# Half-filled contraction chunks of two neighbouring expert tiles share one slot of TensorE

## What was changed

The rests, the last 64 rows of the contraction, leave the resident w2 and the tile's `inter`. The rest of an even tile is written to partitions 0 to 63 of `rests`, that of an odd tile to partitions 64 to 127, and the 64 rows of w2 that belong to it are loaded for each tile into the same partitions of `w2r_sb`. Each tile keeps three full chunks; after the odd tile the two rests of the pair are added. Even tiles use the old result bank, odd tiles the first columns of the bank that holds the transposed values and the attention projection. ScalarE takes results and GpSimd scatters them in pairs. The projection, the masking of values and the value transpose change their places in the step, with waits for the shared bank.

```diff
+        w2r_sb = sb("w2r_sb", [P, TILES // 2, D])
-        inter = sb("inter", [P, 2, ESTRIDE])
+        inter = sb("inter", [P, 2, FULL])
+        rests = sb("rests", [P, TILES // 2, P])
+        def y_of(i):
+            return vp_bank[:, 0:D] if i % 2 else y_bank[:, 0:D]
+
+        def half_rows(i):
+            return slice(REST, P) if i % 2 else slice(0, REST)
...
-            def load_weights(n, p):
+            def load_weights(n, p, t):
...
                 sp.dma_start(w13_sb[:, p, :], w13[ds(row, P), :]).then_inc(weights_in[p], 16)
+                if some(3 * n + p - t % 2 - 4):
+                    sp.wait_ge(y_psum, 3 * n + p - t % 2 - 4)
+                sp.dma_start(w2r_sb[half_rows(t), t // 2, :], w2r[ds(row, REST), :]).then_inc(w2r_in[t // 2], 16)
... GpSimd
-                    if m is not None and some(TILES * m + i):
+                    if m is not None and i % 2 == 0 and some(TILES * m + i):
+                        scatter_y(TILES * m + i - 2)
                         scatter_y(TILES * m + i - 1)
... VectorE
+                rows = half_rows(i)
                 dve.wait_ge(h3_psum, j + 1)
                 dve.wait_ge(silu_ready, j + 1)
+                if some(j - i % 2 - 4):
+                    dve.wait_ge(y_psum, j - i % 2 - 4)
+                nc.vector.tensor_tensor(rests[rows, i // 2, :], h1_bank[i % 3][REST:P, FULL:ESTRIDE],
+                                        act1[REST:P, p, FULL:ESTRIDE], ALU.mult).then_inc(rest_ready, 1)
                 if some(j - 1):
-                    dve.wait_ge(y_psum, j - 1)
-                nc.vector.tensor_tensor(inter[REST:P, p, FULL:ESTRIDE], h1_bank[i % 3][REST:P, FULL:ESTRIDE],
-                                        act1[REST:P, p, FULL:ESTRIDE], ALU.mult).then_inc(rest_ready, 1)
+                    dve.wait_ge(main_psum, j - 1)
...
+                values(k, p)
                 gate(k, 1)
+                values_T(k + 1)
                 choose(k, 0)
-                values(k, p)
                 value_steps(k, p)
...
-                values_T(k + 1)
                 gate(k, 3)
... ScalarE
             def products(m, i):
-                if some(TILES * m + i + 1):
+                j = TILES * m + i
+                if i % 2 == 1 and some(j + 1):
+                    take_y(m, i - 1)
+                    take_y(m, i)
+                if isinstance(j, int) and j == USED - 1:
                     take_y(m, i)
... TensorE
+                if some(b - 1) and (not isinstance(b, int) or b <= MSTEPS):
+                    pe.wait_ge(y_ready, TILES * (b - 1))
...
                 pe.wait_ge(inter_ready, j + 1)
-                if some(j):
-                    pe.wait_ge(y_ready, j)
-                for c in range(EC):
-                    last = nc.tensor.matmul(y_bank[:, 0:D], inter[:, p, c * P:(c + 1) * P], w2_sb[:, ds(at + c * P, P)],
-                                            start=(c == 0), stop=(c == EC - 1))
-                last.then_inc(y_psum, 1)
+                if some(j - 1):
+                    pe.wait_ge(y_ready, j - 1)
+                if i == 1:
+                    pe.wait_ge(vt_ready, m + 2)
+                if i == -1 and some(m - 2):
+                    pe.wait_ge(x1_ready, m - 2)
+                for c in range(EC - 1):
+                    last = nc.tensor.matmul(y_of(i), inter[:, p, c * P:(c + 1) * P], w2_sb[:, ds(at + c * P, P)],
+                                            start=(c == 0), stop=False)
+                last.then_inc(main_psum, 1)
+
+            def down_rest(m, i, tiles):
+                pair = i // 2 % (TILES // 2)
+                pe.wait_ge(w2r_in[pair], 32 * (m + i // 2 // (TILES // 2)) + 16 * tiles)
+                for t in range(i, i + tiles):
+                    rows = half_rows(t)
+                    nc.tensor.matmul(y_of(t), rests[rows, pair, :], w2r_sb[rows, pair, :], start=False, stop=True).then_inc(y_psum, 1)
...
                 tile_up(k, 4)
-                if exists(k - 2):
-                    project(k - 2, k + 2)
                 tile_down(k, 3)
...
                 tile_up(k, 5)
+                if exists(k - 2):
+                    pe.wait_ge(y_ready, TILES * k + 4)
+                    project(k - 2, k + 2)
                 tile_down(k, 4)
```

More of the change, by code:

```diff
@@ L81, in tiles_of, with layer @@
     return range(4 * i, 4 * i + 4) if i < 7 else range(2 * i + 14, 2 * i + 16)
-def layer(nc, x, xt, wqkv, bqkv, wo, bo, g1, b1, g2, b2, wf1, bf1, wf2, bf2, gate, w13, w2,
+def layer(nc, x, xt, wqkv, bqkv, wo, bo, g1, b1, g2, b2, wf1, bf1, wf2, bf2, gate, w13, w2, w2r,
           ident, center, cosf, sinf, older, newer, qmask, vmask, tri, rev, tilegrid, places, column, xn, ys, turned, out):
@@ L128, in layer @@
         place_id = sb("place_id", [P, CHUNK], F16)
-        spare_hot = sb("spare_hot", [P, P * CHUNK // 2])
+        spare_hot = w2_sb[:, E * FULL:E * FULL + P * CHUNK // 2]
+        w2r_sb = sb("w2r_sb", [P, TILES // 2, D])
         hothi = sb("hothi", [P, 2, SLOT_TILES, CHUNK], F16)
@@ L235, in layer @@
         small_in, x_in, weights_in = sem("small_in"), [sem(f"x_in{i}") for i in range(GROUPS_A)], [sem(f"weights_in{i}") for i in range(3)]
-        w2_in = sem("w2_in")
+        w2_in, w2r_in = sem("w2_in"), [sem(f"w2r_in{i}") for i in range(TILES // 2)]
         xT_in, late_in = [sem(f"xT_in{i}") for i in range(GROUPS_A)], sem("late_in")
@@ L246, in layer @@
         qkv_kept = sem("qkv_kept")
-        bo_added, bf2_added, inter_cleared = sem("bo_added"), sem("bf2_added"), sem("inter_cleared")
+        bo_added, bf2_added, main_psum = sem("bo_added"), sem("bf2_added"), sem("main_psum")
         gate_psum, gate_ready, wc_psum, wc_ready, qkv_psum = sem("gate_psum"), sem("gate_ready"), sem("wc_psum"), sem("wc_ready"), sem("qkv_psum")
@@ L342, in _ @@
                 sp.dma_start(dst, src).then_inc(small_in, 16)
-            sp.dma_start(w2_sb, w2).then_inc(w2_in, 16)
+            sp.dma_start(w2_sb[:, 0:E * FULL], w2).then_inc(w2_in, 16)
             xnv = xn.rearrange("(t p) d -> p t d", p=P)
@@ L354, in load_weights @@
                 sp.dma_start(w13_sb[:, p, :], w13[ds(row, P), :]).then_inc(weights_in[p], 16)
+                if some(3 * n + p - t % 2 - 4):
+                    sp.wait_ge(y_psum, 3 * n + p - t % 2 - 4)
+                sp.dma_start(w2r_sb[half_rows(t), t // 2, :], w2r[ds(row, REST), :]).then_inc(w2r_in[t // 2], 16)
             sp.wait_ge(experts_ready, 1)
-            load_weights(0, 0)
+            load_weights(0, 0, 0)
             sp.wait_ge(slots_in[0], 16)
             for p in range(1, 3):
-                load_weights(0, p)
+                load_weights(0, p, p)
             late = [(bo_sb, bo), (wo_sb, wo), (bf2_sb, bf2), (wf1_sb, wf1), (wf2_sb, wf2.rearrange("p (c d) -> p c d", c=FC))]
@@ L376, in step @@
                 for i in range(tiles):
-                    load_weights(2 * m + i // 3 + 1, i % 3)
+                    load_weights(2 * m + i // 3 + 1, i % 3, (i + 3) % TILES)
                     if isinstance(m, int) and m == 0 and i >= 1:
@@ L425, in _ @@
             nc.gpsimd.memset(nhalf_sb, -0.5).then_inc(pool_consts, 1)
-            nc.gpsimd.memset(inter[:, :, FULL:ESTRIDE], 0.0).then_inc(inter_cleared, 1)
             nc.gpsimd.memset(neg_sb, NEG)
@@ L493, in step @@
                         gather_x(TILES * m + i + 3)
-                    if m is not None and some(TILES * m + i):
+                    if m is not None and i % 2 == 0 and some(TILES * m + i):
+                        scatter_y(TILES * m + i - 2)
                         scatter_y(TILES * m + i - 1)
+                    if m is not None and TILES * m + i == USED:
+                        scatter_y(USED - 1)
                     if i == 0 and exists(k - 3):
@@ L618, in _ @@
             nc.vector.tensor_scalar(te_row, tef, float(P), None, ALU.mult)
-            nc.vector.tensor_scalar(te, tef, float(ESTRIDE), None, ALU.mult).then_inc(experts_ready, 1)
+            nc.vector.tensor_scalar(te, tef, float(FULL), None, ALU.mult).then_inc(experts_ready, 1)
             def at(c):
@@ L822, in gated @@
                 j = TILES * m + i
+                rows = half_rows(i)
                 dve.wait_ge(h3_psum, j + 1)
                 dve.wait_ge(silu_ready, j + 1)
+                if some(j - i % 2 - 4):
+                    dve.wait_ge(y_psum, j - i % 2 - 4)
+                nc.vector.tensor_tensor(rests[rows, i // 2, :], h1_bank[i % 3][REST:P, FULL:ESTRIDE],
+                                        act1[REST:P, p, FULL:ESTRIDE], ALU.mult).then_inc(rest_ready, 1)
                 if some(j - 1):
-                    dve.wait_ge(y_psum, j - 1)
-                nc.vector.tensor_tensor(inter[REST:P, p, FULL:ESTRIDE], h1_bank[i % 3][REST:P, FULL:ESTRIDE],
-                                        act1[REST:P, p, FULL:ESTRIDE], ALU.mult).then_inc(rest_ready, 1)
+                    dve.wait_ge(main_psum, j - 1)
                 if within(j + 1):
                     dve.wait_ge(xsT_ready, j + 2)
```

(33 more changed lines are left out.)

## The program it belongs to

```python
# x: 4096 tokens x 128; w1, w3: (8, 448, 128); w2: (8, 128, 448)
x = L0_attn_x
xn = _layernorm(x, axis=-1)
x = x + attention_block(xn) + experts(xn)      # as written in _L0_attn_ref and _L0_ffn_ref
...
h1 = jnp.einsum('th,efh->tef', x, w1)
h3 = jnp.einsum('th,efh->tef', x, w3)
inter = jax.nn.silu(h1) * h3 * g[:, :, None]   # g: weights of the two experts, else 0
y = jnp.einsum('tef,ehf->th', inter, w2)
```

## Baseline

| | before |
|---|---|
| median of 3 runs | 419.03 us (418.04 to 419.55) |
| profiled execution: time, span of the trace | 419.84 us, 418.0 us |
| mean granted TensorE clock | 0.966 |
| TensorE busy (share of the span) | 382.1 us (91%) |
| VectorE busy | 361.5 us (86%) |
| ScalarE busy | 278.2 us (67%) |
| GpSimd busy | 194.1 us (46%) |
| HBM read, written | 51.44 MB, 10.81 MB |

### Its profile

One profiled execution on the slowest core, in us unless ns is written; L12 is line 12 of the kernel. 1 busy time (PEld: TensorE's weight loads), 2 busy tenths in 40 slices (PEclk: granted clock), 3 DMA queues, 4 the chain that ended last, 5 costly groups with the idle time before them and its releaser, 6 DMA issues.

```text
span 418.0 us, 11800 instructions
## 1 busy us (share of the span) xinstructions
PE 382.1 (91%) x3655; PEld 345.8 (83%) x3656; DVE 361.5 (86%) x964; ACT 278.2 (67%) x689; POOL 194.1 (46%) x222
## 2 busy tenths in 40 slices
PE   4999499599999999999999999999998988797886
PEld 4989389499899999999999999899985766574765
DVE  3688957788999999999999999998999789977977
ACT  2599067857677777777777777767778575655423
POOL 4459415346566566666676666666732000000020
PEclk9999569979999999999999999999999999998999
DMA  8982256536565666566565656656521711223132
GB/s 252 261 292 76 82 159 199 193 87 193 145 190 176 173 184 183 182 176 184 179 187 169 186 174 183 177 159 194 161 61 24 206 25 52 59 82 89 25 103 75
DMA packets 59459, 62.26 MB, mean 149 GB/s; under 512 B 23198, under 2 KB 46626, under 8 KB 59296
## 3 DMA queue, kind: packets, MB, share of 16 engines
q1 hardware_dynamic: 53728, 52.69, 43.4%
q0 software_dynamic: 4544, 8.86, 7.0%
q10 hardware_dynamic: 1152, 0.27, 0.3%
HBM read 51.44 MB, written 10.81 MB: 149 GB/s over the span
## 4 chain that ended last, share of the span: by engine, by line
PE 72%; DVE 18%; issue 5%; ACT 3%; DMA 1%; DVEq 0%; ACTq 0%
PE bank L1371 17%; PE bank L1388 15%; PE bank L1378 11%; PE bank L1301 7%; PE bank L1337 4%; PE bank L1414 3%; PE bank L1402 3%; DVE rsum L790 2%; DVE x_sb L859 2%; PE bank L1362 2%; PE bank L1224 2%; PE bank L1352 1%; DVE pT L766 1%; PE bank L1232 1%; PE bank L1246 1%
## 5 line engine op out<-in xcount | busy, mean ns | idle before, releaser
L486 POOL DMA_INDIRECT scratch_ys<-ysb,pair x71 | 75.1, 1058 | 82.8 <-ACT ysb L1115 67.5
L479 POOL DMA_INDIRECT xsb<-scratch_xn,token x71 | 76.8, 1082 | 29.4 <-issue 17.6
L1371 PE MATMUL bank<-xsT,w_sb 128*128 128x128 f32 x568 | 80.2, 285 | 5.5 <-ACT xsT L1109 5.5
L1388 PE MATMUL bank<-w_sb,inter 128*128 x568 | 76.9, 279 | 1.8 <-issue 0.6
L1371 PEld LDWEIGHTS bank<-xsT,w_sb 128*128 128x128 f32 x568 | 70.6, 195 | 9.4 <-ACT xsT L1109 6.0
L1388 PEld LDWEIGHTS bank<-w_sb,inter 128*128 128x128 f32 x568 | 69.9, 194 | 3.5 <-issue 3.1
L1378 PE MATMUL bank<-xsT,w_sb 128*128 128x128 f32 x426 | 60.6, 280 | 0.9 <-ACT act L1102 0.9
L1378 PEld LDWEIGHTS bank<-xsT,w_sb 128*128 128x128 f32 x426 | 54.6, 196 | 1.2 <-ACT act L1102 1.1
L1101 ACT ACTIVATE act<-bank 64x128 f32<-64x128 f32 x71 | 19.1, 269 | 39.8 <-PE bank L1371 37.7
L1301 PEld LDWEIGHTS bank<-kT,qbd 64*128 64x128 f32 x512 | 32.0, 192 | 13.4 <-DVE S L746 7.3
L1301 PE MATMUL bank<-kT,qbd 64*128 64x128 f32 x512 | 38.3, 290 | 5.3 <-DVE S L746 5.3
(11 more groups left out here) (183 smaller groups left out, 791.5 us busy)
## 6 DMA issues: line engine op xcount, KB each, us to landing
w_sb<-in_w SPq DMA_DIRECT2D x71, 448.0 KB
w_sb<-scratch_ys SPq DMA_DIRECT2D x16, 256.0 KB, 4.0
xT<-in_xt SPq DMA_DIRECT2D x8, 256.0 KB, 6.2
x_sb<-in_x SPq DMA_DIRECT2D x8, 256.0 KB, 6.8
w_sb<-in_w SPq DMA_DIRECT2D x1, 2048.0 KB, 9.4
scratch_xn<-xn_sb SPq DMA_DIRECT2D x8, 256.0 KB, 5.5
scratch_turned<-on SPq DMA_DIRECT2D x15, 128.0 KB
outT<-scratch_turned SPq DMA_DIRECT2D x60, 32.0 KB
```

The source lines that it names most:

```text
L479: nc.gpsimd.indirect_dma_start(xsb[:, j % 3, :], None, xn, bass.IndirectOffsetOnAxis(ap=token[:, j:j + 1], axis=0)).then_inc(slots_in[j % ...
L486: nc.gpsimd.indirect_dma_start(ys, bass.IndirectOffsetOnAxis(ap=pair[:, j:j + 1], axis=0), ysb[:, j % 3, :], None, bounds_check=2 * NTOK - ...
L1371: last = nc.tensor.matmul(h1_bank[i % 3][:, c * P:(c + 1) * P], w13_sb[:, i % 3, c * P:(c + 1) * P], xsT[:, p, :], start=True, stop=True)
L1388: last = nc.tensor.matmul(y_bank[:, 0:D], inter[:, p, c * P:(c + 1) * P], w2_sb[:, ds(at + c * P, P)], start=(c == 0), stop=(c == EC - 1))
```

## Forecast, written ahead of the run

The prediction took TensorE to bound the kernel where the change acts. Rest pairs save 6.1 us, stalls take back 1.5 us, leaving 4.6 us: 414.4 us, 8 in 10 between 411.3 and 418.6 us.

## On the chip

Slower: a run takes 1.7% more time than it did.

The changed kernel takes 426.25 us (median of 10 runs, 424.4 to 427.53), the kernel before 419.01 us beside it. The ratio is 1.017, 95% interval 1.0144 to 1.0196: slower by 7.2 us.

A forecast was written before the change was run, and what follows sets the result against it.

The forecast's parts named there:

- The engine that bounds: Between 150 and 200 us TensorE is busy all 50.00 us, VectorE 47.38 us, so time off TensorE there shortens the kernel.
- The price of a pair of rests: Down product: four 64-row records at 0.068 us cost 0.27 us instead of 0.44 us, 6.1 us over 35 pairs.
- the pairwise hand-over: Result banks passed in pairs between ScalarE and TensorE, named only as part of the way to a slower end, 422 us.
- The wait for the value transpose: Odd down products wait for the value transpose, moved up behind the second gate; VectorE would not stand still for head transposes.
- the 1.5 us that I had taken off: Allowance for some stalls, as VectorE's idle time falls from 2.6 to about 1.3 us in 50; subtracted from 6.1 us.
- The way to a slower end: VectorE, with pairwise bank hand-overs, stops TensorE once a step, about 0.25 us beyond the saving: 422 us; slower 0.12.

## Afterwards

### Why the prediction was wrong

The forecast was 414.4 us (411.3 to 418.6) with 0.77 for faster; measured were 426.25 us against 419.01 us.

- **The engine that bounds was right.** The forecast took TensorE for the engine whose time is the kernel's, as it had been busy for all of 150 to 200 us. Time off its work was to shorten the kernel and time that it waits to lengthen it; both showed in the steps.
- **The price of a pair of rests was wrong.** I took 0.068 us a record from scores that run sixteen records in two row groups in a row, so 0.27 us a pair against 0.44 us, 6.1 us in all (35 x 0.17 us is 6.0 us). The pair took 0.42 us in the trace. The sixteen scores took 1.09 us behind products of 128 rows but 0.89 us, 0.056 us a record, right behind a pair: their price holds 0.20 us that is paid once, on entering the row groups, and I had spread it over sixteen records. Worked out from these rows, a pair pays the same 0.20 us for four records: 4 x 0.056 + 0.20 = 0.42 us, which is what the trace has. What there was to gain came from the neighbours, the scores that no longer pay the entry. Replacing the 64-row rests by rests over all 128 rows, in a kernel whose gathers are on time, cost 3.0 us by the medians (419.78 against 416.77 us) and 2.3 us by the ratios, half of the 6.1 us or less. The Trainium skill, page "TensorEngine Tiling (Array Packing)", section "Key Properties", says that a change of the tiling mode, not of the tile, drains TensorE. The traces agree: 0.20 us more at the entry to the scores behind products of 128 rows than behind rests of 64, and 0.15 us more for a transpose of 128 rows behind a pair.
- **The main cause of the slowdown, a late gather in GpSimd's queue, was not in the forecast.** I had read the pairwise hand-over as one between ScalarE and TensorE, named no gather, and put what two scatters ahead of a gather cost at nothing. GpSimd issues scatters and gathers in one order. With results that end in pairs, two scatters of 1.0 to 1.3 us each stood ready at once ahead of a gather that took 5.00 us to land, and TensorE waited for that tile for up to 1.04 us, and then for what hangs on it. Three runs show it: with one scatter per turn the changed kernel took 416.77 us, with the late gather moved ahead of the two scatters 417.08 us, against 426.25 us; with the added weight loads left out it still took 424.26 us. So the order in GpSimd's queue costs 9.2 to 9.5 us of the changed kernel by the medians and 8.4 to 9.2 us by the ratios to the kernel before, more than the whole loss of 7.2 us. Pairing the scatters alone, in the kernel before, cost nothing (418.71 us): there the first scatter runs while the second result is still being made.
- **The wait for the value transpose was named but priced by the wrong row.** I said that VectorE would not stand still for the head transposes, and it hardly did (0.4 us in two waits between 120 and 300 us). But TensorE waits for what VectorE makes of them. With the gathers on time, steps took 20.89 and 21.14 us in turn, where a step without any stall takes 20.67 us: 0.22 and 0.47 us a step in turn, about 4 us over twelve (an estimate), against the 1.5 us that I had taken off. The down product of one tile in six now waits for the value transpose, and started 0.32 us after it in one step (at 218.98 us, the transpose having ended at 218.66 us). With the value masking moved behind the gate, so that the transpose ended 0.20 us later, the steps were 0.1 us longer and the kernel took 419.44 us. That this wait is what holds TensorE is argued from the rows; no run left it out. A part of the hold falls on the second half of the up product just ahead (0.79 us instead of 0.67 us in the chain), which waits for the rest product of the gate; how much belongs to each was not told apart.
- **The way to a slower end** named the wrong engine. It had VectorE, with the hand-overs between ScalarE and TensorE, hold TensorE for 0.25 us a step beyond the saving, which gave 422 us; slower had a chance of 0.12. What held TensorE stood in GpSimd's queue, and intervals of up to 22.67 us came where 20.98 us had stood.

In sum, by steps: the pairs save 0.3 us a step, the holds by VectorE's work take about the same back, and the late gathers put some 9 us on top. The two kernels without the late gather came out 2 us below the one before (0.9969 with an interval up to 1.0001, and 0.995 with one up to 0.9981), though their steady steps are as long as before. In the traces of the kernel before and of the one with a scatter per turn (spans 418.0 and 414.8 us) more than half of the difference lies behind the last masking product, where both have the same 242 matmul records: 40.56 us at a granted clock of 0.95 against 38.89 us at 1.00. Another part is one step of 22.26 us before, with stalls that the other trace lacks (21.12 us). The kernel before with its scatters paired lacked both in its trace too (span 414.5 us), at a median of 418.71 us. So these 2 us are no gain that can be put down to the pairs of rests; what they are is left open.

### What to carry to other kernels

When a change makes two results end at once, follow both through every queue behind them: what stands after the second consumer's work in the same engine's program moves back by a whole turn, though that engine is busy for less than half of the time. Take the price of a small product in a row group from a case with the same neighbours; in a long run what is paid once at its entry (0.20 us here) is spread thin, and a pair that stands alone pays it in full. A bank that gets a second tenant makes the old tenant's reader part of the new tenant's critical path, and its hold is read at the writer, not at the reader.

### What the runs showed of the hardware

- Four records of 64 rows in two row groups took 0.42 us between products of 128 rows, four of 128 rows in their place 0.45 us. Sixteen of 64 rows took 1.09 us behind products of 128 rows and 0.89 us right behind a pair of rests. Worked out from these: 0.20 us once at the entry to the row groups, then 0.056 us a record.
- Two transposing records of 128 rows took 0.22 us behind products of 128 rows and 0.37 us behind a pair of rests: the cost of leaving the row groups moves to the next product.
- A gather of 128 rows of 512 bytes took 4.0 to 5.1 us from its issue to its landing in the chain of the changed kernel, 1.0 us of it on GpSimd.
